# Sparse experts ahead of the dense ones, weight products spread out, and the sum of batches 2 and 3 moved to TensorE and ScalarE

## The diff under test

Five things move. Of the dense tiles, expert 6's tiles 14 and 15 and expert 7's batch 0 are put between the first steps of the sparse experts, and expert 7's batch 1, which stood ahead of the last sparse product, goes behind it. Groups 3 and 4 of `combined` go into the search, groups 5 to 7 behind the first scores of the second attention, in the place of eight `keep_clock` products. Batches 2 and 3 of `x_in + y[1] + y[2]` are summed by TensorE, by products with the identity that accumulate in a bank each, and ScalarE copies them back into `x_in`; GpSimd no longer adds. The bias products go ahead of the way back, and a row of ten `keep_clock` products is gone. ScalarE instead of VectorE normalises batch 1. VectorE makes the search's first candidates while it waits for the router.

```diff
-KEEP_BACK = 4, 4, 10
+KEEP_BACK = 4, 4
+ROUTED, SEARCHED = 3, 5
+DENSE_FIRST = TILES - TPB // 2
...
@@ pe: search
                 dense_up(s + 1)
-                if STEPS - TPB <= s:
+                if s < OT:
+                    combined_product(ROUTED, s)
+                elif s < OT + 2:
+                    for k in range(2 * (s - OT), 2 * (s - OT) + 2):
+                        combined_product(ROUTED + 1, k)
+                if STEPS - TPB <= s < STEPS - 1:
                     dense_down(0, s - (STEPS - TPB))
...
@@ pe: experts
-            for t in range(DENSE_EARLY + 1, TILES):
+            for t in range(DENSE_EARLY + 1, DENSE_FIRST):
                 dense_down(0, t)
             pe.wait_ge(ids_slots_ready, 2 * PARTS)
-            dense_down_batch(1, 0)
...
             transpose_rows(0)
+            for t in range(DENSE_FIRST, TILES):
+                dense_down(0, t)
             up(0)
             transpose_rows(1)
+            pe.wait_ge(dense_added, TILES)
+            for t in range(TPB // 2):
+                dense_down(1, t)
             for e in range(SPARSE):
                 if e + 1 < SPARSE:
                     up(e + 1)
                 if e + 2 < SPARSE:
                     transpose_rows(e + 2)
+                if e == 0:
+                    for t in range(TPB // 2, TPB):
+                        dense_down(1, t)
                 if e == 1:
                     pe.wait_ge(dense_added, TILES + TPB)
-                if e == SPARSE - 1:
-                    dense_down_batch(1, 1)
                 down(e)
-            for b in range(2, B):
+            for b in range(1, B - 1):
                 dense_down_batch(1, b)
-
             for half in range(2):
                 bias_rows(half)
-            for g in range(WHILE_LN, GEMMS):
-                combined(g)
+            dense_down_batch(1, B - 1)
+            for half in range(2):
+                bias_everywhere(half)
+            def back_sum(b, src, first=False):
+                nc.tensor.matmul(back_bank[b - 2][:, :], k32("ident"),
+                                 src[:, TPB * b:TPB * (b + 1), :].rearrange("p j d -> p (j d)"),
+                                 start=first, stop=False, skip_group_check=True)
+
             pe.wait_ge(expert_ready, HALVES * SPARSE)
             keep_clock(KEEP_BACK[0], ctx_bank)
-            pe.wait_ge(y_half[0], 32)
-            keep_clock(KEEP_BACK[1], ctx_bank)
-            pe.wait_ge(y_loaded[0], 16)
-            keep_clock(KEEP_BACK[2], ctx_bank)
-
+            pe.wait_ge(x_first, 1)
+            for b in range(2, B):
+                back_sum(b, x_in, first=True)
+            keep_clock(KEEP_BACK[1], TX)
+            pe.wait_ge(y_half[1], 32)
+            for b in range(2, B):
+                back_sum(b, y_back[1])
+
+            def last_sums():
+                for b in range(2, B):
+                    pe.wait_ge(y_loaded[b], 16)
+                    product = nc.tensor.matmul(back_bank[b - 2][:, :], k32("ident"),
+                                               y_last(b).rearrange("p j d -> p (j d)"), start=False, stop=True,
+                                               skip_group_check=True)
+                    product.then_inc(back_psum, 1)
 
             def ramp():
 
-                pe.wait_ge(w21_ready, WHILE_LN + 1)
-                for half in range(2):
-                    bias_everywhere(half)
-                pe.wait_ge(w21_ready, WHILE_LN + 2)
-                pe.wait_ge(c21_copied, 1)
+                last_sums()
+                pe.wait_ge(c21_copied, 2)
...
+            def last_combined():
+                pe.wait_ge(att[1].ring_read, use_max(att[1], 0) + 2)
+                for g in range(SEARCHED, GEMMS):
+                    combined(g)
...
@@ pe_attention
-                    if L.a == 1:
-                        keep_clock(KEEP_RAMP, TX)
+                    if first_scores is not None:
+                        first_scores()
...
@@ act_attention
+            def copy_back(b):
+                act.wait_ge(back_psum, b - 1)
+                nc.scalar.activation(x_in[:, TPB * b:TPB * (b + 1), :].rearrange("p j d -> p (j d)"), back_bank[b - 2][:, :],
+                                     ACT.Copy).then_inc(back_copied, 1)
+
+            def normalise():
+                act.wait_ge(root_ready, 1)
+                for t in range(TPB, 2 * TPB):
+                    nc.scalar.activation(xn[:, t, :], x_in[:, t, :], ACT.Identity, bias=ln_a[:, t:t + 1],
+                                         scale=rstd[:, t:t + 1]).then_inc(xn_act, 1)
...
-                ramp(0)
-                ramp(1)
                 rounded_q(0)
-                ramp(2)
+                copy_back(2)
+                normalise()
+                copy_back(3)
                 tokens(1)
...
@@ pool
-            pool.wait_ge(xn_dve[2], TPB)
-            for b in range(2, B):
-                span = slice(TPB * b, TPB * (b + 1))
-                pool.wait_ge(y_half[1], 32)
-                chain.step(P_.tensor_tensor(x_in[:, span, :], x_in[:, span, :], y_back[1][:, span, :], ALU.add))
-                chain.settle()
-                pool.wait_ge(y_loaded[b], 16)
-                P_.tensor_tensor(x_in[:, span, :], x_in[:, span, :], y_last(b), ALU.add).then_inc(sum_pool, 1)
             for b in range(2, B):
                 pool_normalise(pool, chain, x_in, 2, b)
...
@@ dve
             dense_sum(1, 0, x_in)
-            for e in range(SPARSE - 1):
+            for e in range(SPARSE):
                 scale_rows(e)
-            dense_sum(1, 1, x_in)
-            scale_rows(SPARSE - 1)
-            dense_sum(1, 2, x_in)
-            dense_sum(1, 3, x_in)
+            for b in range(1, B):
+                dense_sum(1, b, x_in)
...
                 if step == 1:
                     dve_refine(dve, chain, 2, 1)
-                    for t in range(TPB, 2 * TPB):
-                        dve_normalise(x_in, 2, t)
+                    span = slice(TPB, 2 * TPB)
+                    V.scalar_tensor_tensor(ln_a[:, span], moments[:, span, 0], -1.0, rstd[:, span], ALU.mult,
+                                           ALU.mult).then_inc(root_ready, 1)
                 elif step >= 2:
                     b = step
-                    dve.wait_ge(sum_pool, b - 1)
+                    dve.wait_ge(back_copied, b - 1)
                     dve_moments(chain, 2, x_in, b)
```

More of the change, by code:

```diff
@@ L36 @@
 WARM0 = 6, 4
-KEEP_RAMP = 8
 KEEP_VALUES = 7
 KEEP_ROUTER = 2
-KEEP_BACK = 4, 4, 10
+KEEP_BACK = 4, 4
 Y_BUFFERS = 3
@@ L108, in build @@
         last_ctx, last_sum = ring[0], ring[1]
-        w21_bank = TX, ring[2], score_bank[0], ring[2]
+        w21_bank = TX, ring[2], score_bank[0]
         fin_bank = ring[2], ctx_bank, score_bank[0], ring[0]
+        back_bank = sum_bank, ctx_bank
         dense_ring = bank[0], bank[1], bank[6], bank[7]
-        dense_bank = (bank[3], bank[4], bank[0], bank[1]), (bank[7], bank[2], bank[0], bank[1])
+        dense_bank = (bank[3], bank[4], bank[0], bank[7]), (bank[7], bank[2], bank[0], bank[1])
         dispatch = nc.dram_tensor("dispatch_rows", [N_TOK, ROW], F32).ap()
@@ L252, in build @@
         moments_ready = [sem(f"moments_ready{n}") for n in range(4)]
-        log_ready, rough_ready, sum_pool = sem("log_ready"), sem("rough_ready"), sem("sum_pool")
+        log_ready, rough_ready = sem("log_ready"), sem("rough_ready")
+        x_first, back_psum, back_copied = sem("x_first"), sem("back_psum"), sem("back_copied")
+        root_ready, xn_act = sem("root_ready"), sem("xn_act")
         xn_dve = [sem(f"xn_dve{n}") for n in range(4)]
@@ L339, in wait_tokens_early @@
             on_dve = 1 + n // 2
-            if b < on_dve:
+            if n == 2 and b == 1:
+                engine.wait_ge(xn_act, j + 1)
+            elif b < on_dve:
                 engine.wait_ge(xn_dve[n], TPB * b + j + 1)
@@ L517, in pe_fill @@
                 pe.wait_ge(L.ring_read, u - 2)
+            if L.a == 1 and u == use_q(L, 2):
+                pe.wait_ge(w21_ready, ROUTED + 2)
             return ring[u % 3]
@@ L531, in pe_project_q1 @@
             if L.a == 1 and i == 0:
-                pe.wait_ge(c21_copied, 2)
+                pe.wait_ge(back_copied, 2)
             q_product(L, 1, i, q1_bank[i]).then_inc(L.q1_psum, 1)
@@ L636, in keep_clock, with pe_attention @@
                 nc.tensor.matmul(dst[:, :], ksm("ones"), ksm("neg0"), start=True, stop=True)
-        def pe_attention(pe, L, n, aside, ramp=None):
+        def pe_attention(pe, L, n, aside, ramp=None, first_scores=None):
             def keys_ready(b):
@@ L660, in pe_attention @@
                 pe_scores(pe, L, 0, g)
+            if L.a == 1:
+                pe.wait_ge(back_copied, 1)
             pe_transpose_tokens(pe, n, 1, sum_bank)
@@ L722, in act_tokens, with act_attention @@
                                  ACT.Copy).then_inc(xn_t_ready[n], 1)
-        def act_attention(act, L, n, ramp=None):
+        def act_attention(act, L, n, first_scores=None):
```

(104 more changed lines are left out.)

1 line of the change is left out of this document (removed).

## The program it belongs to

```python
def reference(x, ctx_1024, ...):
    x = x + L0_xattn(layernorm(x), ctx_1024)     # 16 heads of 8, rotary, 32 keys in a batch
    x = x + L0_ffn(layernorm(x))                 # 8 experts, each takes its 256 best tokens of 2048
    x = x + L1_xattn(layernorm(x), ctx_1024)     # 8 heads of 16, rotary
    x = x + L1_ffn(layernorm(x))                 # 8 products over 256 tokens each, no activation
    return x

def L0_ffn(x):                                   # xf = x, flat
    S = softmax(xf @ Wr + br)
    G, idx = top_k(S.T, 256)                     # by expert
    mid = silu(xf[idx] @ W_up[e // 2] + b_up[e // 2])
    out = mid @ W_down[e] + b_down[e]
    return zeros.at[idx].add(G[..., None] * out)

def L1_ffn(x):                                   # g: block of 256 tokens
    h1 = x[g] @ W1[g].T + b1[g]
    return h1 @ W2[g].T + b2[g]
```

## The kernel as it stood

| what | us |
|---|---|
| median of three runs | 207.06 |
| the profiled execution's own time | 206.25 |
| span of its trace | 204.4 |
| PE busy / DVE / ACT / POOL in 70 to 96 us (search) | 22.6 / 19.4 / 11.1 / 0.4 |
| the same in 112 to 132 us (sparse experts) | 19.5 / 4.2 / 9.9 / 14.3 |
| the same in 132 to 144 us (dense rest, way back) | 12.0 / 6.6 / 2.3 / 4.7 |
| the same in 144 to 163 us (head of the second attention) | 15.1 / 16.5 / 7.2 / 9.2 |

### Its profile

The page is one execution under the profiler, slowest core; times in us unless marked ns, Lnnn a source line. Parts: engine busy times, 40 slices in busy tenths (PEclk is TensorE's granted clock), DMA queues, the critical chain, the costliest instruction groups (busy, mean ns, idle before and its releaser), DMA issues.

```text
span 204.4 us, 3818 instructions
## 1 busy us (share of the span) xinstructions
PE 178.4 (87%) x1447; PEld 124.6 (61%) x1447; DVE 134.3 (66%) x397; ACT 74.2 (36%) x160; POOL 92.2 (45%) x131
## 2 busy tenths in 40 slices
PE   4698899999999987799799999999976898979970
PEld 4463344655588843467698799999523346355860
DVE  0787797968176477776864112438789796974794
ACT  2323605454532552442100554204043525345340
POOL 4083898151405600000177677870091782457570
PEclk9999999999999999999999999999999999999996
DMA  5999999970201210000012211486800000000014
GB/s 131 397 377 437 410 424 343 292 217 1 58 0 45 61 13 2 3 0 0 3 46 60 61 39 39 40 232 169 257 2 0 0 3 0 0 0 3 2 51 154
DMA packets 17441, 22.34 MB, mean 109 GB/s; under 512 B 3696, under 2 KB 13424, under 8 KB 16912
## 3 DMA queue, kind: packets, MB, share of 16 engines
q1 hardware_dynamic: 15408, 19.68, 27.5%
q0 software_dynamic: 1440, 1.62, 4.3%
q10 hardware_dynamic: 576, 0.81, 1.2%
HBM read 16.01 MB, written 6.09 MB: 108 GB/s over the span
## 4 chain that ended last, share of the span: by engine, by line
PE 61%; DVE 27%; POOL 3%; issue 3%; DMA 2%; ACT 2%; DVEq 0%
PE bank L1427 10%; DVE m_max L805 4%; PE bank L629 4%; PE bank L1555 4%; PE bank L1565 4%; PE bank L567 4%; PE bank L527 4%; PE bank L1486 3%; PE bank L1404 3%; PE bank L620 3%; PE bank L584 3%; PE bank L636 3%; PE bank L499 3%; DVE stats L863 3%; PE bank L613 2%
## 5 line engine op out<-in xcount | busy, mean ns | idle before, releaser
L980 POOL DMA_INDIRECT probs<-dispatch_rows,slot_token x12 | 11.6, 966 | 34.6 <-DVE slot_token L1286 31.3
L805 DVE TENSOR_REDUCE m_max<-bank 128x16 f32<-128x512 f32 x24 | 15.4, 685 | 8.6 <-PE bank L543 8.6
L904 POOL TENSOR_SCALAR ln_v<-moments 128x4 f32<-128x4 f32 x10 | 2.0, 195 | 42.2 <-DVE moments L866 42.1
L994 POOL DMA_INDIRECT y<-xn_t,slot_token x12 | 15.3, 1273 | 5.5 <-DVE xn_t L1316 3.1
L527 PE MATMUL bank<-xn_t,w_att 128*128 128x512 f32 x32 | 16.0, 613 | 1.4 <-ACT xn_t L721 1.1
L721 ACT ACTIVATE xn_t<-bank 128x512 f32<-128x512 f32 x16 | 9.5, 594 | 15.5 <-PE bank L499 15.4
L758 ACT ACTIVATE probs<-bank 128x512 f32<-128x512 f32 x24 | 13.0, 592 | 5.3 <-PE bank L574 5.2
L567 PE MATMUL bank<-q_t,k_bd 32*128 32x512 f32 (+1 forms) x48 | 13.8, 640 | 0.0
L1414 PE MATMUL bank<-xn_t,w_up 128*128 128x512 f32 x24 | 13.2, 631 | 0.0
L1316 DVE TENSOR_SCALAR xn_t<-bank,probs 128x128 f32<-128x128 f32 x12 | 3.7, 347 | 13.8 <-PE bank L1565 13.8
L499 PE MATMUL bank<-c,xn 128*128 128x128 f32 x64 | 10.6, 282 | 2.3 <-POOL xn L927 2.1
(11 more groups left out here) (166 smaller groups left out, 439.3 us busy)
## 6 DMA issues: line engine op xcount, KB each, us to landing
y<-zero SPq DMA_DIRECT2D x3, 1024.0 KB, 26.8
w2t<-in_w2t SPq DMA_DIRECT2D x1, 2048.0 KB, 13.3
w<-in_w SPq DMA_DIRECT2D x1, 2048.0 KB, 17.7
w_down<-in_w_down SPq DMA_DIRECT2D x1, 1536.0 KB, 24.5
x_in<-in_x SPq DMA_DIRECT2D x4, 256.0 KB, 6.7
dispatch_rows<-xn SPq DMA_DIRECT2D x4, 256.0 KB, 2.4
xn<-y SPq DMA_DIRECT2D x1, 1024.0 KB, 4.8
probs<-y SPq DMA_DIRECT2D x4, 256.0 KB, 3.8
```

The costliest lines, as they stand in the source:

```text
L805: nc.vector.tensor_reduce(m_max[:, i * per:(i + 1) * per, 0:L.heads], ring[u % 3][:, :].rearrange("p (j h k) -> p j h k", j=per, h=L.heads ...
L980: P_.indirect_dma_start(rows[:, e * HALVES + h, :], None, dispatch, bass.IndirectOffsetOnAxis(ap=slot_token[:, c:c + 1].bitcast(U32), axis ...
L994: P_.indirect_dma_start(y[Y_OF[e]], bass.IndirectOffsetOnAxis(ap=slot_token[:, c:c + 1].bitcast(U32), axis=0), expert_out[:, e, h, :], Non ...
```

## Timing with the edit

Change in run time: -1.2%.

The changed kernel takes 204.9 us (median of 11 runs, 204.09 to 206.34), the kernel before 207.89 us (11 runs, 206.73 to 208.67). The ratio is 0.9882, with a 95% interval of 0.9849 to 0.9915: 2.5 us less by the ratio (the medians of all runs lie 3.0 apart). A second, shorter set of the changed kernel gave 205.49 us (4 runs) and a ratio of 0.9896 (0.9848 to 0.9943).

What follows compares the result with a forecast made beforehand. TensorE was taken to bound the experts, then the way back and VectorE's normalisation to set the second attention's start. From 207.06 us, 1.5 for batch 0's sum and 1.5 in the head came off, giving 204.1 us, range 202.7 to 206.3.

Steps and rivals of the forecast that it cites:

- The last sparse product 4 us earlier: Sparse experts on TensorE: dense products moved behind and waits filled end the last sparse product some 4 us earlier.
- The last scatter 2.4 us earlier: Way back on GpSimd: its last scatter, paced by its own issues, moves up about 2.4 us, the loads with it.
- Batch 0 summed 1.5 us earlier: Way back on VectorE: waits for loads fall away, so batch 0 is summed about 1.5 us earlier.
- VectorE's first add of the way back: Way back: the 2.29 us add, behind the last dense batch, starts hardly earlier than now.
- The waits for loads that fall away: Way back on VectorE: the adds lose waits for loads of 1.13 us and 0.4 us before that.
- 1.5 us in the head: Head of the second attention: net gain about 1.5 us from less VectorE work, against ScalarE's longer list.
- 1.12 us for taking the normalisation of batch 1 from VectorE: Head of the second attention: VectorE loses the 1.12 us of normalising batch 1.
- about 1 for the operation on four columns: Head, on VectorE: the 1.23 us operation, slow while GpSimd was adding, should take a fifth of that.
- 0.6 for ScalarE's longer list: Head of the second attention: ScalarE's longer list gives back about 0.6 us of the gain.
- The combined weights in idle time: Groups of combined weights on TensorE: they sit in idle time or replace unused products; no cost counted.
- The clock, the strongest way to the other side: Head: TensorE idles, its clock falls, 15 us of work stretch some 4 us, ending at 208.3; slower overall 0.07.
- The base and the sum: Whole kernel: 207.06 us less 1.5 less 1.5 gives 204.1 us.

## Afterwards

### Why the prediction was right in its sum and wrong in several of its terms

Times "behind the first attention" are counted from the start of VectorE's add of batch 2 at the end of the first attention.

**The main cause.** The kernel became 2.5 us faster by the ratio (0.9882, 0.9849 to 0.9915; the medians are 207.89 and 204.9 us) for two reasons of about equal size. First, VectorE no longer works beside GpSimd's adds in the head of the second attention: with four adds put back on GpSimd on numbers that nobody uses, the kernel took 206.7 us (ratio 0.9958) and its span behind the first attention was 1.2 us longer. Second, the first sparse steps come ahead of dense tiles that now fill TensorE's waits for row copies: with the old order put back alone, the kernel took 206.48 us (ratio 0.993), and the span was 1.1 us longer. Together they are 2.3 us, beside the 2.2 us that the same comparison, with the second trace of the changed kernel, gives for the whole change. The ratios alone are less sharp. That with the unused adds (0.9925 to 0.9992) lies clear of the first set of the changed kernel (0.9849 to 0.9915) and overlaps the second (0.9848 to 0.9943). That of the old order (0.9904 to 0.9957) overlaps both. The share of the adds rests besides on the time from the start of VectorE's add of the query halves to the end of the span, 51.20 and 51.22 us in the changed kernel and 52.34 with the unused adds; that of the order rests on the traces, in which every kernel with the new order reaches the last add of batch 0 between 84.10 and 84.15 us behind the first attention, and the one with the old order at 85.18.

**The last sparse product 4 us earlier: right.** It ended 73.38 us behind the first attention before, 69.23 and 69.26 after: 4.1 us. The parts hold too: 2.68 us of dense products went behind it, two waits of 0.47 us for row copies are filled, and 0.45 came from the end of the search.

**The last scatter 2.4 us earlier: too much; it was 1.75.** This is a term that was mis-sized. The 2.68 us batch of dense products stood ahead of the sixth expert only, and the sixth expert's two scatters queue behind the fifth's in any case. From the fourth expert on, where rows are added to what is there, one scatter takes 1.55 to 1.63 us of GpSimd beside 0.96 to 1.00 for the first three experts, 3.7 us for an expert with the gaps, while TensorE needs 2.86. So the last scatter moves with the fourth expert's first one, and that moved 1.73 us (67.65 to 65.92). Of this 0.45 came from the end of the search and 1.3 from the order. 2.4 us of the 4.1 were lost on GpSimd's queue.

**Batch 0 summed 1.5 us earlier: too much; it was 0.9.** The step said that VectorE's first add of the way back, behind the last dense batch, starts hardly earlier than now. It starts 0.6 us later (80.53 behind the first attention beside 79.94), since the dense batch 1 and the bias rows, 2.68 and 1.9 us, now stand behind the last sparse product and ahead of the last dense batch. The waits for loads that fall away are 1.57 us, close to the 1.13 and 0.4 stated; 1.57 less 0.6 is about 0.9. Once these waits are gone, TensorE sets the time of batch 0 and not the loads: with the old order put back alone no add waited for a load either, and yet batch 0's last add started at 85.18, no earlier than in the kernel before (85.03). What the new order adds is the 0.94 us of TensorE's waits that it fills. Whether the last dense batch placed ahead of the bias rows would give the 0.6 back was not tried.

**1.5 us in the head: the size nearly right, the division wrong, and the size in part luck.** 2.2 less 0.9 leaves 1.3 us. The forecast counted 1.12 us for taking the normalisation of batch 1 from VectorE, about 1 for the operation on four columns, and took off 0.6 for ScalarE's longer list. The 1.12 is the step that failed. With the normalisation back on VectorE alone, the kernel took 205.18 us (ratio 0.9855) and the same span within 0.1 us. VectorE's first maxima came 0.3 us later, but the projection of batch 1 started at the same time (96.85 behind the first attention beside 96.82), since TensorE transposes batch 1's tokens only behind its scores of batch 0, at 95.49 and 95.48, and ScalarE's longer list fills a wait of 1.56 us for these transposes. The 1.12 less the 0.6 was thus 0.5 too much, and contention that the forecast left out, 0.35 on the add of the query halves, made up for most of it. Nearly all that the head brought is contention that went away: 1.07 us on the operation on four columns, 0.35 on the add of the query halves. The Trainium skill states in "SBUF — State Buffer", section "SBUF: two separate sides", that VectorE and GpSimd share one pair of ports as an exclusive lock, and that the loser waits for the other's whole instruction. The trace agrees for these two: 512 numbers in each of 128 rows cost 0.4 us more, four numbers 1.07 us more, which is a wait and not a slower pace, and the slow operation on four columns ended within 0.03 us of a GpSimd add, both before (154.10 and 154.08) and with the unused adds (154.81 and 154.78). Where the projection had come so late that GpSimd's adds were over, the two operations took their usual 0.69 and 0.16 us.

**The combined weights in idle time: nearly.** Of the eight groups of weight products, groups 3 and 4 in the search cost nothing: the first counting product stood 13.09 us behind the first attention before and 13.02 after, and the search's end came 0.45 us earlier, as a dense tile left its last step. The search's first candidates made early bring next to nothing (0.07), since TensorE is itself not done with its products when VectorE has the first comparison ready. Groups 5 to 7 (2.68 us), put behind the first scores, ended 0.3 us after GpSimd had batch 2 normalised (161.43 and 161.11), so there they hold TensorE's transposes by at most 0.3.

**The clock, the strongest way to the other side: it didn't happen, and the runs show that it was close.** The forecast feared that without ten of the unused products TensorE idles, its clock falls and the kernel takes 208.3 us. With the identity products the clock stayed at 1.00. With the sums back on GpSimd and those products gone, the median was 208.07 us. In the longest of its ten executions (210.0 us) TensorE idled 2.2 us and the clock fell to the 1.2 GHz level for more than 10 us; the five executions with a mean clock of 0.963 to 0.970 took 208.39 us or more, the five with 0.983 to 0.985 took 207.75 or less. With 13 more unused products in the idle stretch none of ten took more than 207.21. So the identity products are work that also keeps the clock. The Trainium skill says in "TensorE: Matmul & The Clock Gate", section "What's actually happening", that a clock gate follows how busy TensorE has recently been; the trace agrees, with a granted clock of 0.61 in the stretch behind the idle one in that longest execution.

**The base and the sum.** The forecast took 3.0 us from 207.06 us, the median of three runs; 11 runs gave 207.89 for the same kernel, so the base was 0.8 too low. 204.9 us was measured where 204.1 was forecast, and these 0.8 are the base, as the medians lie 3.0 apart. By the ratio the change took only 2.5 us, 0.5 less than forecast, and there the term that failed is batch 0's sum, taken as 1.5 us where 0.9 was there.

### What to carry to other kernels

Moving work off a queue that seems to be idle can pay through its neighbour: look for operations that take a multiple of their usual time while another engine runs, and price the move by that excess. When products are brought forward, follow each through the queue behind it, and ask which expert's (or tile's) arrival starts the part in which that queue never waits: only what stands ahead of that one counts. Moving operations to another engine is worth nothing when what comes next waits for a third engine in either case, here for TensorE's transposes. Where one wait falls away, look for the next limit: here the loads gave way to TensorE's own list, and then the waits filled in that list counted. And products that carry a sum at a place where TensorE waits can be cheap twice, as here they also kept its clock.

### What the runs showed of the hardware that was not expected

- The start of an execution alone moves it by up to 2 us: the point at which the first attention is over lay at 58.74 to 60.79 us in eight traces, with the same code ahead of it. The same eight start-up products took 1.06 us in some and 1.91 to 1.92 in others, although the record of the granted clock shows 1.00 there in the traces of before and after. Those eight are not all of it: with the unused adds they took 1.06 us too, but the granted clock fell to 0.50 from 10 to 12 us, and the point lay at 60.23. Two spans can be equal (204.4 and 204.3) while the medians differ by 3 us.
- An indirect scatter that adds to its rows held GpSimd for 1.55 to 1.63 us, a plain one for 0.96 to 1.00 (128 rows of 128 numbers each).
- The landing of equal loads varied by over 1 us between two traces of the same kernel (5.59 and 4.45 us), and the end, counted from the first attention, moved by 0.67. With the old order and with the unused adds the same loads took 5.33 and 5.74 us.
- VectorE's two multiplications by the rotary table just ahead of the add of the query halves, which read one operand from TensorE's banks, kept their 0.69 us beside GpSimd's adds; the add that follows them, with both operands in SBUF, took 1.04 to 1.09 instead of 0.69.
